# A six-stage kernel: half of the scan's inputs made by TensorE, another softplus, and fp16 halves in the last stage

### What is the reference?

```python
# fifth block
delta = jax.nn.softplus(dt_raw @ W_dt + b_dt)       # 1024 inner channels x 512 tokens
A = -jnp.exp(A_log)                                 # 16 states a channel
dA = jnp.exp(delta[..., None] * A)
dBx = delta[..., None] * Bp[:, :, None, :] * xv[..., None]
h = scan: h[t] = dA[t] * h[t-1] + dBx[t]            # along each sequence of 64 tokens
y = jnp.einsum('bldn,bln->bld', h, Cp)
return (y + xv * D) @ W_out
# sixth block
h = jnp.einsum('nh,ehd->end', xt, up_proj)          # E = 8, 512 -> 2 * 512
hidden = jax.nn.silu(h[..., :D]) * h[..., D:]
out_e = jnp.einsum('end,edh->enh', hidden, down_proj)
out = jnp.einsum('ne,enh->nh', gate, out_e)         # gate: two experts a token
```

### What does the change do?

In the scan, the inputs of every second round are products of the turned `delta * xv` with diagonal matrices of B, made by TensorE straight into PSUM banks 2 and 3; the decays of these rounds go to SBUF. The diagonals are made once by GpSimd. The rows of B are needed for the other rounds only. GpSimd weighs five rounds of eight. Softplus is computed on pairs of blocks: `Abs`, `Exp`, a cut at 1/64 in both directions, `Ln` and `Square` on ScalarE, and six instructions of 1024 values on VectorE. In the sixth stage the up weights, scaled by 64, and the tile's rows are each split into an fp16 upper and lower half, the upper by ScalarE, the lower by VectorE, and each fp32 up product becomes three fp16 products; the split weights have two buffers of their own.

```diff
-        e_B = wbuf[:, 1, 0:NS * N]
+        e_B = wbuf[:, 1, 0:8 * N]
+        e_diag = wbuf[:, 1, 8 * N:16 * N].rearrange("p (n i t) -> p n i t", n=8, i=NT)
+        e_BT = ar.take(NT * NS, NT)
+        e_dxT = ar.take(2 * N, 2)
         e_C = [hn[:, 0:8 * N], wbuf[:, 0, 0:8 * N]]
         e_negA = stat(128)
+        e_cut, e_sq_bias, e_ln_cut = stat(1), stat(1), stat(1)
+        CUT = 1 / 64
+        SQ_SCALE, SQ_BIAS, SQ_ADD = 0.5723244509246557, -0.4367857060459141, 0.8092182177423681
+
+        def e_pair(v, p):
+            return flat(v)[:, 2 * N * p:2 * N * (p + 1)]
         STEPS = NS // 2
-        POOL_WEIGHS = (1, 4, 6)
+        POOL_WEIGHS = (1, 3, 4, 5, 7)
...
+        def e_by_pe(j):
+            return j % 2 == 1
+
+        def e_kept_decay(j):
+            return e_pair(e_dA, j // 2 % 4)
...
+                bank = ringS.claim(pe)
+                for i in range(NT):
+                    mm = nc.tensor.transpose(ps[:, bank, S * i:S * (i + 1)], e_ssm[0:S, P * i:P * (i + 1)], ident[0:S, 0:S])
+                ringS.fill(mm)
+                marks["BT"] = fillsS.n
                 for c in range(8):
                     group(ringS, lambda k: ps[:, k, :], [(e_wdt[0:RANK, P * c:P * (c + 1)], e_ssm[0:RANK, :])])
                 marks["dt"] = fillsS.n
+
+                def turned_inputs(c, bank):
+
+                    for i in range(NT):
+                        mm = nc.tensor.transpose(ps[:, bank, P * i:P * (i + 1)], e_dx[:, c, P * i:P * (i + 1)], ident)
+                    return mm
+
                 for g in range(NS // G):
-                    for first in (0, NS):
-                        for n in range(first + G * g, first + G * (g + 1)):
+                    for which, first, n_rows in (("B", 0, 2), ("C", NS, 4)):
+                        for n in range(G * g, G * g + n_rows):
                             group(ringS, lambda k: ps[:, k, :],
-                                  [(ident[0:S, RANK + n:RANK + n + 1].broadcast_to([S, P]), e_ssm[0:S, :])])
+                                  [(ident[0:S, RANK + first + n:RANK + first + n + 1].broadcast_to([S, P]), e_ssm[0:S, :])])
+                            e_row_at[which, n] = fillsS.n
+                    if g == 2:
+                        pe.wait_ge(delta_made, 1)
+                        ringS.fill(turned_inputs(0, ringS.claim(pe)))
...
+                def inputs(j):
+
+                    c, m = j // STEPS, j % STEPS
+                    pe.wait_ge(diag_made, m + 1)
+                    if c:
+                        pe.wait_ge(dxT_made, c)
+                    if j >= 3:
+                        pe.wait_ge(h_made, j - 1)
+                    for i in range(NT):
+                        for n in range(2):
+                            mm = nc.tensor.matmul(ps[:, 2 + n, P * i:P * (i + 1)], e_dxT[:, c % 2, P * i:P * (i + 1)],
+                                                  e_diag[:, m - 1 + n, i, :], start=True, stop=True)
+                    mm.then_inc(pe_inputs, 1)
+
+                def y_sums(j):
+
+                    c, m = j // STEPS, j % STEPS
+                    by_pool, by_dve = e_weighed(j)
+                    if m == 0:
+                        if c:
                             pe.wait_ge(y_taken, c)
-                        for n in range(2):
-                            mm = nc.tensor.matmul(ps[:, Y_BANK, :], ident, e_hC[:, 2 * (j % 4) + n, :],
-                                                  start=(m == 0 and n == 0), stop=(m == STEPS - 1 and n == 1))
-                        mm.then_inc(y_made, 1)
-                        if m == 0 and c:
-                            project(c - 1, range(NT - 1))
+                        if c < 7:
+                            turned_inputs(c + 1, Y_BANK).then_inc(dx_turned, 1)
+                        if c:
+                            project(c - 1, (0,))
+                        if c < 7:
+                            pe.wait_ge(dxT_made, c + 1)
+                    if m in POOL_WEIGHS:
+                        pe.wait_ge(hc_pool, by_pool)
+                    else:
+                        pe.wait_ge(hc_dve, by_dve)
+                    for n in range(2):
+                        mm = nc.tensor.matmul(ps[:, Y_BANK, :], ident, e_hC[:, 2 * (j % 4) + n, :],
+                                              start=(m == 0 and n == 0), stop=(m == STEPS - 1 and n == 1))
+                    mm.then_inc(y_made, 1)
+                    if m in (1, 2) and c:
+                        project(c - 1, (m,))
+
+                for j in range(8 * STEPS + 3):
+                    if j < 8 * STEPS and e_by_pe(j):
+                        inputs(j)
+                    if j >= 3:
+                        y_sums(j - 3)
...
-                def small_exp(c):
-                    act.wait_ge(dt_arg, c + 1)
-                    nc.scalar.activation(e_dx[:, c, :], flat(e_dA)[:, N * c:N * (c + 1)], ACT.Exp).then_inc(dt_exp, 1)
-
-                for c in range(8):
-                    from_bank(e_de[:, c, :], whole, ACT.Identity, bias=col("b_dt")[:, c:c + 1])
-                    if c:
-                        small_exp(c - 1)
-                small_exp(7)
-                for c in range(8):
-                    act.wait_ge(dt_exp, c + 1)
-                    nc.scalar.activation(flat(e_h)[:, N * c:N * (c + 1)], e_dx[:, c, :], ACT.Ln, bias=1.0).then_inc(dt_ln, 1)
+                from_bank(e_BT, lambda k: ps[:, k, 0:NT * S].rearrange("p (i n) -> p i n", i=NT)[:, :, RANK:RANK + NS],
+                          ACT.Copy)
+
+                def small_exp(p):
+                    act.wait_ge(dt_arg, p + 1)
+                    nc.scalar.activation(e_pair(e_dx, p), e_pair(e_dA, p), ACT.Exp, scale=-1.0).then_inc(dt_exp, 1)
+
+                for p in range(4):
+                    for c in (2 * p, 2 * p + 1):
+                        from_bank(e_de[:, c, :], whole, ACT.Identity, bias=col("b_dt")[:, c:c + 1])
+                    if p:
+                        small_exp(p - 1)
+                    act.wait_ge(ringS.emptied, takes.n)
+                    nc.scalar.activation(e_pair(e_dA, p), e_pair(e_de, p), ACT.Abs).then_inc(dt_arg, 1)
+                small_exp(3)
                 act.wait_ge(neg_a, 2)
+                nc.scalar.activation(e_ln_cut, e_cut, ACT.Ln, bias=1.0)
+                def logs(p):
+
+                    act.wait_ge(dt_cut, p + 1)
+                    nc.scalar.activation(e_pair(e_hC, p), e_pair(e_dx, p), ACT.Square, scale=SQ_SCALE, bias=e_sq_bias)
+                    nc.scalar.activation(e_pair(e_dA, p), e_pair(e_dA, p), ACT.Ln, bias=1.0).then_inc(dt_ln, 1)
+
+                def rows_of(g):
+
+                    for n in range(G * g, G * g + 2):
+                        from_bank(e_B[:, N * (n // 4 * 2 + n % 2):N * (n // 4 * 2 + n % 2 + 1)], whole, ACT.Copy)
+                    for n in range(G * g, G * (g + 1)):
+                        from_bank(e_C[n // 8][:, N * (n % 8):N * (n % 8 + 1)], whole, ACT.Copy)
 
                 def decays(j):
                     c, m = j // STEPS, j % STEPS
-                    if j >= 2:
-                        act.wait_ge(h_made, j - 1)
-                        act.wait_ge(hc_dve, e_weighed(j - 2)[1])
-                    if m == 0:
-                        act.wait_ge(delta_made, c + 1)
+                    if e_by_pe(j):
+                        act.wait_ge(delta_made, 4)
+                        if j >= 8:
+                            act.wait_ge(h_made, j - 7)
+                    else:
+                        if j >= 2:
+                            act.wait_ge(h_made, j - 1)
+                            act.wait_ge(hc_dve, e_weighed(j - 2)[1])
+                        if m == 0:
+                            act.wait_ge(delta_made, c // 2 + 1)
                     for n in range(2):
                         a = NS * c + 2 * m + n
-                        ins = nc.scalar.activation(ps[:, 2 * (j % 2) + n, :], e_de[:, c, :], ACT.Exp,
-                                                   scale=e_negA[:, a:a + 1])
+                        out = e_kept_decay(j)[:, N * n:N * (n + 1)] if e_by_pe(j) else ps[:, n, :]
+                        ins = nc.scalar.activation(out, e_de[:, c, :], ACT.Exp, scale=e_negA[:, a:a + 1])
                     ins.then_inc(da_made, 1)
 
-                for g in range(NS // G):
-                    for n in range(G * g, G * (g + 1)):
-                        from_bank(e_B[:, N * n:N * (n + 1)], whole, ACT.Copy)
-                    for n in range(G * g, G * (g + 1)):
-                        from_bank(e_C[n // 8][:, N * (n % 8):N * (n % 8 + 1)], whole, ACT.Copy)
-                    for j in ((0, 1), (2,), (3,), (4, 5))[g]:
-                        decays(j)
-                for j in range(6, 8 * STEPS):
+                logs(0)
+                logs(1)
+                rows_of(0)
+                logs(2)
+                rows_of(1)
+                logs(3)
+                decays(0)
+                rows_of(2)
```

(191 more changed lines are left out.)

12 lines of the change are left out of this document (removed).

### Where does the old version spend its time?

The page is one execution under the profiler, slowest core; times in us unless marked ns, Lnnn a source line. Parts: engine busy times, 40 slices in busy tenths (PEclk is TensorE's granted clock), DMA queues, the critical chain, the costliest instruction groups (busy, mean ns, idle before and its releaser), DMA issues.

```text
span 2363.0 us, 28999 instructions
## 1 busy us (share of the span) xinstructions
PE 2032.1 (86%) x11576; PEld 1172.0 (50%) x11576; DVE 1206.1 (51%) x2348; ACT 895.9 (38%) x1512; POOL 636.4 (27%) x268
## 2 busy tenths in 40 slices
PE   7989898898989896869799699499998967775996
PEld 3545454555555554324477477244444323333884
DVE  4545454546455556975634344412314769993111
ACT  3445444535353543424156366111122533431221
POOL 3253534436261620000100100000001059991001
PEclk9999999999999998979799899799998668997998
DMA  7020211202020204011378488556930000006785
GB/s 281 1 84 1 84 44 42 78 7 85 1 84 1 60 1 178 0 71 72 142 285 356 162 315 339 230 191 221 341 147 7 0 0 0 0 1 224 303 307 193
DMA packets 77445, 291.98 MB, mean 124 GB/s; under 512 B 6528, under 2 KB 37504, under 8 KB 64304
## 3 DMA queue, kind: packets, MB, share of 16 engines
q1 hardware_dynamic: 64496, 262.35, 30.1%
q10 hardware_dynamic: 10256, 19.40, 2.3%
q0 software_dynamic: 2560, 8.39, 1.1%
HBM read 275.18 MB, written 18.87 MB: 124 GB/s over the span
## 4 chain that ended last, share of the span: by engine, by line
PE 62%; DVE 10%; issue 7%; POOL 7%; ACT 7%; DMA 5%; SPq 1%; POOLq 0%; ACTq 0%; DVEq 0%
PE ps L459 34%; PE ps L744 11%; ACT arena L1099 3%; PE ps L881 3%; DMA wbuf<-in_ctxT 2%; PE ps L537 2%; PE ps L549 2%; PE ps L844 2%; POOL arena L1514 2%; PE ps L701 2%; POOL arena L1525 2%; POOL arena L1473 2%; DVE arena L1685 1%; PE ps L565 1%; DVE wbuf L1685 1%
## 5 line engine op out<-in xcount | busy, mean ns | idle before, releaser
L459 PE MATMUL ps<-arena,wbuf 128*128 128x400 f16 (+2 forms) x1792 | 393.6, 372 | 11.4 <-issue 6.8
L459 PE MATMUL ps<-wbuf,arena 128*128 128x512 f16 (+2 forms) x1400 | 348.4, 404 | 5.2 <-DVE arena L1685 4.5
L459 PEld LDWEIGHTS ps<-arena,wbuf 128*128 128x128 f16 (+1 forms) x1792 | 192.2, 111 | 192.6 <-issue 88.8
L744 PEld LDWEIGHTS ps<-arena,wbuf 128*128 128x128 f32 x2368 | 276.5, 196 | 16.4 <-issue 13.8
L744 PE MATMUL ps<-arena,wbuf 128*128 128x128 f32 x2368 | 277.6, 279 | 5.8 <-issue 5.8
L1473 POOL TENSOR_TENSOR arena<-arena,cols 128x1601 f32<-128x1601 f32 x64 | 181.5, 2858 | 354.0 <-DVE small L1722 353.4
L1685 DVE SCALAR_TENSOR_TENSOR arena<-ps,arena 128x512 f16<-128x512 f32 (+2 forms) x236 | 140.2, 631 | 225.2 <-ACT arena L1052 225.2
L459 PEld LDWEIGHTS ps<-wbuf,arena 128*128 128x128 f16 (+2 forms) x1400 | 147.4, 109 | 182.8 <-issue 40.7
L1685 DVE SCALAR_TENSOR_TENSOR wbuf<-ps,wbuf 128x400 f16<-128x400 f32 (+3 forms) x256 | 137.8, 576 | 172.6 <-ACT wbuf L1052 171.9
L1029 ACT ACTIVATE arena<-ps 128x512 f32<-128x512 f32 x134 | 84.2, 640 | 334.8 <-PE ps L459 169.7
L1052 ACT ACTIVATE wbuf<-ps 128x400 f16<-128x400 f32 (+3 forms) x256 | 120.9, 510 | 196.8 <-PE ps L459 195.4
(11 more groups left out here) (286 smaller groups left out, 2792.2 us busy)
## 6 DMA issues: line engine op xcount, KB each, us to landing
wbuf<-in_wC SPq DMA_DIRECT2D x20, 2052.0 KB, 7.5
wbuf<-in_wC SPq DMA_DIRECT2D x20, 2048.0 KB, 12.4
wbuf<-in_wF SPq DMA_DIRECT2D x15, 2048.0 KB, 7.9
wbuf<-in_ctx SPq DMA_DIRECT2D x48, 512.0 KB, 7.3
arena<-in_ctxT SPq DMA_DIRECT2D x24, 800.0 KB, 6.9
wbuf<-in_wF SPq DMA_DIRECT2D x15, 1024.0 KB, 8.1
wbuf<-in_wB SPq DMA_DIRECT2D x12, 1024.0 KB, 8.8
wbuf<-in_ctxT SPq DMA_DIRECT2D x14, 800.0 KB, 8.2
```

The costliest lines, as they stand in the source:

```text
L459: mm = nc.tensor.matmul(out(bank), a, b, start=(k == 0), stop=(k == len(pairs) - 1))
L744: mm = nc.tensor.matmul(ps[:, bank, P * f:P * (f + 1)], up[:, c, P * o:P * (o + 1)], c_xg[:, c, :], start=(c == 0), stop=(c == C - 1))
```

### How long did it take before?

| | |
|---|---|
| time, median of 3 | 2365.83 us |
| profiled execution's own time, its span | 2364.83 us, 2363.0 us |
| granted TensorE clock over the span | 0.916 |
| busy over the span: TensorE, VectorE, ScalarE, GpSimd | 2032, 1206, 896, 636 us |
| fifth stage, entry to the scan (1860 to 1932 us) | TensorE's clock 0.50 |
| fifth stage, scan (1932 to 2125 us): TensorE, VectorE, ScalarE, GpSimd busy | 150, 183, 79, 185 us; clock 0.90 |
| fifth stage, a product with the rows of C on VectorE | 1.22 us |
| fifth stage, the sum `y + xv * D` on VectorE | 0.75 us |
| sixth stage, tiles (2180 to 2340 us) | TensorE busy without a gap, clock 1.00; 301 GB/s in 2220 to 2260 us |

### What was predicted before the run?

Bounds: softplus on VectorE, then TensorE's rows, at the fifth stage's entry; TensorE in the new scan, replacing GpSimd; about 9.8 us per sixth-stage tile. Sum: 2366 - 14 - 9 - 18 = 2325 us, between 2308 and 2346.

### What happened to the run time?

New time over old: 0.9863, so faster.

The changed kernel takes 2334.07 us (median of 4 runs, 2331.4 to 2334.99) where the kernel before took 2366.18 us beside it: 32.1 us faster, ratio 0.9863, 95% interval 0.9846 to 0.988. The profiled execution took 2334.33 us; its span is 2332.1 us at a mean granted clock of 0.923.

A forecast was written before the change was run, and what follows sets the result against it.

The forecast's parts named there:

- A shorter softplus and fewer rows of B start the scan 14 us earlier.: Fifth stage, entry: softplus ends near 1887 us, 24 rows for 32 near 1901, scan runs from 1903 not 1917; gain 14.
- TensorE takes over as the slowest engine of the scan, at 24.5 us a block where GpSimd had 25.6.: Fifth stage, scan: TensorE about 24.5 us a block, against VectorE 22.7 and GpSimd 21.2; gain 8 x 1.1 = 9 us.
- A tile of the sixth stage takes 9.8 us where it took 11.02.: Sixth stage, tiles: fp16 up products 5.5 us for 7.14, a tile 9.8 us for 11.02; gain 15 x 1.2 = 18 us.
- the forecast's way to the other side: Fifth stage, scan: TensorE at the low clock takes 48 us a block; two blocks cost 48 us, ending about 2373 us.

### Why was the prediction right, and where its sum was off?

The forecast was 2325 us, 2308 to 2346; the time is 2334.07, so its direction and range hold, and its gain of 41 us is 9 too large. That it is off by no more is partly luck: the two stages it counted won 49.6 us and not 41, and two stretches that it put at nothing took 12.0 and 6.7 us back (49.6 - 12.0 - 6.7 = 30.9 us, the difference of the two profiled executions). The main cause of the measured gain: the fifth stage is 29.5 us shorter and the sixth stage's 15 tiles 20.1 us, and 12.0 us are given back between them. With the fifth stage's part alone the kernel took 2341.3 us (2367.4 beside it), with the sixth's alone 2356.3.

- *A shorter softplus and fewer rows of B start the scan 14 us earlier.* Right mechanism, too small. With the start of the scan taken as the second block's first scan less the time of one block, it moved by 19.6 us, from 1919 us (1917 in the forecast) to 1899 (1903 in the forecast), with the times of the changed kernel put 6.7 us back so that the stage begins where it did before. On that axis softplus ended at 1883 us where 1887 was forecast, and the last row at 1897 where 1901 was. With the new softplus alone the stage was 17.3 us shorter. What bounds the entry now is as forecast: TensorE spreads the rows of B and C over the partitions at the granted clock of 0.50, 1.74 us a row. In the changed kernel's own times softplus ends at 1890 us, and the second round's scan waits for the rows and the first diagonal products until 1908.
- *TensorE takes over as the slowest engine of the scan, at 24.5 us a block where GpSimd had 25.6.* Right. A block takes 24.17 us with TensorE busy 168.3 of 168.3 us; 7.7 us were forecast for the seven blocks behind the first, 8.9 came. But TensorE leads narrowly: with 2.6 us a block of output projections left out, a block still took 23.89 us, and VectorE's scans waited for GpSimd's inputs instead.
- *A tile of the sixth stage takes 9.8 us where it took 11.02.* It takes 9.51. The up products cost 5.4 to 5.6 us, where 5.5 were worked out from fp16 products of the first stage. The weights came at 349 GB/s (350 were forecast), and ScalarE, put at some 8 us a tile, was busy 6.7 (63.2 us in 2190 to 2280 us); neither held the products up as feared: 20 us won, not 18.
- *The step that failed: the sum had no term for the way into the sixth stage and so took it as unchanged.* It became 12.0 us longer. The first tiles' weights are now split, and the next ones loaded, while GpSimd sends the routed rows to memory, and they ran into it. Four of the eight sends took 1.9 us beside VectorE's splits, 0.97 without; the rows landed 7.6 us after the last send, behind two 2 MB loads issued in the middle of the sends, in place of 1.8 us. With VectorE's splits, and the loads that follow them, held until the rows were written, the stretch was 9.5 us shorter and the kernel took 2319.5 us. The other 2.5 us: 1.2 between the turn and the first send, also seen with the fifth stage's part alone, and 1.2 to split the first tile's rows before their products. When only the loads were held, the sends beside the splits were as slow as before and the rows landed 1.8 us after the last one; but the loads were let go together with the read of the rows, and nothing was won (46.6 us against 46.5), since that read took 8.6 us in place of 2.7.
- *TensorE stays at the low clock for two blocks of the scan, and the change costs time (2373 us):* the forecast's way to the other side, and it did not come. The granted clock was 0.50 until the rows were done, 0.66 in 1904 to 1915 us and 0.89 in 1915 to 1930, before the second block; from 1932 us it was 1.00.
- *What stays open:* the profiled execution reached the fifth stage 6.7 us later than that of the kernel before, through code that is the same; 3.6 us of them lie in the first 940 us and 3.0 in the fourth stage. Over six variants with the same first four stages this point lay between 1801.2 and 1807.6 us; the fourth stage alone took 274.6 to 275.0 us in some executions and 277.7 to 277.9 in others, each kind with and without the sixth stage's new code. So at least the fourth stage's part looks like a spread between executions, but the one profile of the kernel before lies below all seven others, and whether a part belongs to the change wasn't settled.

The Trainium skill bears on the slow sends: its "GPSIMD Engine Reference", section Specifications, states that GpSimd shares its SBUF interfaces with VectorE and that the two contend where a VectorE instruction has two SBUF inputs. The trace agrees: the splits read two SBUF tensors, and the sends beside them took 1.9 us against 0.97. It shows once more in the fifth stage's softplus, where GpSimd's first input took 3.24 us beside such instructions, against 2.35 in the scan, whose VectorE instructions have an operand in PSUM. There VectorE lost time too: its instruction took 3.25 us, where the same one took 1.28 with GpSimd idle.

```profile
1870.42 3.24 POOL L1656 TENSOR_TENSOR arena<-arena,wbuf 128x1024 f32<-128x1024 f32 x1 [15.77 <-DVE arena L2434]
...
1871.49 3.25 DVE L2431 SCALAR_TENSOR_TENSOR arena<-arena,small 128x1024 f32<-128x1024 f32 x1
...
1878.56 1.28 DVE L2431 SCALAR_TENSOR_TENSOR arena<-arena,small 128x1024 f32<-128x1024 f32 x1
```

### What carries over to other kernels?

Work moved early into idle time is free only if it slows nothing on the way out of that idle time: list what the critical engine waits for there, here eight small sends and one read, and keep large loads and VectorE's splits off those 12 us and the read behind them. Hold such work behind the last small transfer that matters: held behind the one before it, the loads cost the read of the rows what they had cost their landing. And read a gain of a few microseconds stretch by stretch between marks that both traces have, since the whole held 4 to 7 us here that the edit had no visible part in, and one lost stretch hid behind two larger gains.

### What did the runs show of the hardware?

- TensorE's clock can fall and stay low while the engine is busy. In the changed kernel the granted clock was 1.00 in 1830 to 1845 us and 0.66 in 1845 to 1861 us, with TensorE busy 15.3 of these 16 us on fp32 products with 32 and then 64 rows in the array. While it spread the rows (fp32 products with 64 rows in the array and one column repeated) the clock was 0.50, 1.2 GHz, with TensorE busy 24.4 of 25 us (1867 to 1892) and all of 1893 to 1903 us. When the 128-row inputs and sums followed, it was 0.66, then 0.89 (1915 to 1930 us) and then 1.00. All eight traces have 0.50 at the rows; the kernel before had it for 21 us with TensorE busy 20.8. A record of 512 columns took 0.87 us there against 0.43 us in the scan.
- Two 2 MB loads from another queue lengthened a 2.7 us transfer of rows to 8.6 us, whichever of the two they met: the landing of the sent rows in the changed kernel, the read of the rows when the loads were held back.
- A scan of 1024 values takes 2.28 us whether decays or inputs are the operand in PSUM, and VectorE's instructions on 1024 values 1.22 to 1.28 us where two on 512 take 1.38, so the pairing itself is a small part of what softplus won.
